# Picking table rows by one-hot products: the table split into two float32r parts, sources matched from SBUF, one group in 10 picked instead of one in 20

**Trace summary.** How to read it: one execution, slowest core, us unless ns; L and a number is a source line. 1 busy time by engine, 2 the same in 40 slices (tenths; PEclk the granted TensorE clock), 3 DMA queues, 4 the chain that set the end, 5 groups by cost and what they waited for, 6 DMA issues and landing times.

```text
span 2403.4 us, 48109 instructions
## 1 busy us (share of the span) xinstructions
PE 2132.1 (89%) x12449; PEld 1276.8 (53%) x12449; DVE 1749.5 (73%) x3479; ACT 830.9 (35%) x1280; POOL 1666.6 (69%) x1729
## 2 busy tenths in 40 slices
PE   5998998988989888989888888898897699999996
PEld 5544444444444444544444444444444488888883
DVE  6776767766767767767676777676766688888886
ACT  5322222222323222322222222232222255555554
POOL 5777777777777777777777777777777555555542
PEclk8999999999999999999999999999999699999997
DMA  7555555555545555555555555555555577777741
GB/s 190 172 176 159 176 163 172 172 163 163 176 158 177 176 159 173 166 159 177 171 163 163 172 169 171 159 176 176 160 168 164 186 257 252 252 252 254 244 165 54
DMA packets 176101, 429.80 MB, mean 179 GB/s; under 512 B 36954, under 2 KB 64986, under 8 KB 175911
## 3 DMA queue, kind: packets, MB, share of 16 engines
q1 hardware_dynamic: 128488, 330.91, 40.4%
q0 software_dynamic: 47136, 96.53, 15.5%
q10 hardware_dynamic: 288, 0.26, 0.0%
HBM read 318.71 MB, written 108.86 MB: 178 GB/s over the span
## 4 chain that ended last, share of the span: by engine, by line
POOL 56%; PE 22%; issue 19%; DMA 1%; DVE 1%; ACT 1%; DVEq 0%; POOLq 0%; SPq 0%; ACTq 0%
POOL edge_buf L623 55%; PE ps L843 8%; PE ps L832 8%; PE ps L853 2%; PE ps L796 1%; DMA edge_buf<-p_table,src_idx 1%; PE ps L907 1%; PE ps L773 0%; PE ps L908 0%; PE ps L788 0%; DVE edge_buf L1063 0%; PE ps L762 0%; DMA x_sb<-in_x 0%; ACT edge_buf L1048 0%; PE ps L770 0%
## 5 line engine op out<-in xcount | busy, mean ns | idle before, releaser
L623 POOL DMA_INDIRECT edge_buf<-p_table,src_idx x1473 | 1396.2, 948 | 459.0 <-issue 446.9
L796 PE MATMUL ps<-agg,x_sb 128*128 128x512 f32 x1862 | 877.8, 604 | 6.2 <-ACT edge_buf L974 6.2
L1139 DVE TENSOR_SCALAR agg<-ps,node_id 128x512 f32<-128x512 f32 x931 | 644.3, 743 | 2.1 <-ACT ps L980 2.1
L974 ACT ACTIVATE edge_buf<-ps,vecs 128x512 f32<-128x512 f32 x391 | 268.5, 687 | 1024.0 <-PE ps L773 1015.3
L1132 DVE TENSOR_TENSOR edge_buf<-edge_buf,ps 128x512 f32<-128x512 f32 x372 | 255.6, 687 | 442.8 <-PE ps L788 281.7
L796 PEld LDWEIGHTS ps<-agg,x_sb 128*128 128x128 f32 x1862 | 333.8, 195 | 292.6 <-issue 255.1
L773 PE MATMUL ps<-edge_buf,wT 128*128 128x512 f32 x744 | 414.5, 639 | 0.0
L788 PE MATMUL ps<-ident,edge_buf 128*128 128x128 f32 x1473 | 235.7, 283 | 195.5 <-DMA edge_buf<-p_table,src_idx 194.8
L788 PEld LDWEIGHTS ps<-ident,edge_buf 128*128 128x128 f32 x1473 | 174.0, 143 | 442.4 <-DMA edge_buf<-p_table,src_idx 347.1
L656 POOL TENSOR_SCALAR edge_buf<-edge_buf,bn_k 128x1024 f32<-128x1024 f32 x196 | 234.0, 1194 | 209.3 <-PE ps L832 194.8
L965 ACT ACTIVATE edge_buf<-ps 128x512 f32<-128x512 f32 x391 | 233.3, 597 | 298.8 <-PE ps L762 297.7
(11 more groups left out here) (104 smaller groups left out, 1068.3 us busy)
## 6 DMA issues: line engine op xcount, KB each, us to landing
edge_buf<-in_edge_attr SPq DMA_DIRECT2D x130, 768.0 KB
z_edges<-edge_buf SPq DMA_DIRECT2D x130, 768.0 KB
edge_buf<-z_edges SPq DMA_DIRECT2D x130, 768.0 KB, 4.3
win_rows<-p_table SPq DMA_DIRECT2D x1920, 0.5 KB
edge_buf<-p_table,src_idx POOLq DMA_INDIRECT x1473
agg<-in_src SPq DMA_DIRECT2D x19, 256.0 KB, 3.4
p_table<-x_sb SPq DMA_DIRECT2D x7, 448.0 KB, 2.8
agg<-inverse_counts SPq DMA_DIRECT2D x31, 101.0 KB, 4.6
```

The lines of the kernel that those rows point to most:

```text
L623: pool.indirect_dma_start(out=g_buf[0:rows, r % U, k * C:(k + 1) * C], out_offset=None, in_=p_dram[:, :], in_offset=bass.IndirectOffsetOnA ...
L796: pe.matmul(pick_bank, x_sb[:, a, :], node_hot[:, order % RING, :], start=(a == 0), stop=False).then_inc(node_hot_used, 1)
L974: act.activation(z_buf[:, n % EB, 0:edges], bank[:, 0:edges], ACT.Identity, bias=vecs[:, 5:6]).then_inc(saved, 1)
L1139: dve.tensor_scalar(node_hot[:, order % RING, :], src_bank, node_id[:, a:a + 1], None, ALU.is_equal).then_inc(node_hot_ready, 1)
```

**Starting point.**

| what | value |
|---|---|
| median of 3 runs | 2401.62 us |
| the profiled execution, its time | 2405.2 us |
| its span | 2403.4 us |
| TensorE busy | 2132.1 us, 89% of the span |
| VectorE busy | 1749.5 us, 73% |
| GpSimd busy | 1666.6 us, 69% |
| ScalarE busy | 830.9 us, 35% |
| GpSimd gather instructions | 1473, the last starts at 1883.4 us |
| mean granted TensorE clock | 0.969 of full speed |

**Task.**

```python
h = relu(layernorm(x))
e = concatenate([h[src], edge_attr], axis=1) @ w1.T + b1      # 200000 x 128
e = elu(batchnorm(e, bn1_w, bn1_b))
s = segment_sum(e, dst, 6250)
agg = s / maximum(cnt, 1)[:, None]
o = concatenate([h, agg], axis=1) @ w2.T + b2
out = x + elu(batchnorm(o, bn2_w, bn2_b))
```

**Patch.** The table is split, in the first 14 steps of the edge stage, into `p_high` (the upper bits, by a mask) and `p_low` (the rest), both float32r, in new places in SBUF; `x_sb` and part of `agg` are what they overlay. A one-hot block is now float32r too, and is multiplied by `p_high` and by `p_low`: two float32r products in place of one f32 product. The spread source numbers go to SBUF as int16 instead of to PSUM as f32, and the comparison reads them there. PICKED goes from every 20th group (19 in all) to every 10th from 24 (36 in all), and the ring from 10 to 5 one-hot matrices; three of these lie where `one_hot` is, whose clearing moves from the start to behind the last pick. The raw source numbers have one buffer instead of two, over `w1_sb` and `w2_sb`.

```diff
-GAP = 20
-RING = 10
+GAP = 10
+RING = 5
+HIGH_BITS = -4096
...
-    PICKED = range(GAP + 2, LOOPED, GAP)
+    SPLIT_STEPS = 2 * LTURNS
+    PICKED = range(SPLIT_STEPS + GAP, LOOPED, GAP)
...
-        node_hot = agg[:, 0, 0:RING * GE].rearrange("p (r e) -> p r e", e=GE)
-        src_all = agg[:, 0, RING * GE:(RING + 2) * GE].bitcast(I32).rearrange("p (r e) -> p r e", e=GE)
+        p_high = sb_over("p_high", x_base, [P, NT, C], F32R)
+        p_low = sb_over("p_low", agg_base, [P, NT, C], F32R)
+        src_16 = agg[:, 0, NT * C:NT * C + GE // 2].bitcast(I16)
...
+        node_hot_a = sb_over("node_hot_a", hot_base, [P, 3, GE], F32R)
+        node_hot_b = sb("node_hot_b", [P, RING - 3, GE], F32R)
+        high_now = sb_over("high_now", rest_base, [P, LC], F32)
...
                 pe.wait_ge(node_hot_ready, order + 1)
-                pe.matmul(pick_bank, x_sb[:, a, :], node_hot[:, order % RING, :],
-                          start=(a == 0), stop=False).then_inc(node_hot_used, 1)
+                if order == 0:
+                    pe.wait_ge(low_ready, LTURNS)
+                    pe.wait_ge(high_ready, LTURNS)
+                pe.matmul(pick_bank, p_high[:, a, :], node_hot[order % RING], start=(a == 0), stop=False)
+                last = pe.matmul(pick_bank, p_low[:, a, :], node_hot[order % RING], start=False, stop=False)
+                last.then_inc(node_hot_used, 1)
...
-                act.activation(src_bank.rearrange("p (k g) -> p k g", k=K),
-                               src_all[:, j % 2, :].rearrange("p (g k) -> p k g", k=K), ACT.Copy).then_inc(src_ready, 1)
+                act.activation(src_16.rearrange("p (k g) -> p k g", k=K),
+                               src_all.rearrange("p (g k) -> p k g", k=K), ACT.Copy).then_inc(src_ready, 1)
+
+            def split_high(i):
+
+                act.wait_ge(low_ready, i + 1)
+                act.wait_ge(p_out, 16 * LTURNS)
+                act.activation(p_high[:, i * LT:(i + 1) * LT, :].rearrange("p t c -> p (t c)"), high_now[:, :], ACT.Copy).then_inc(high_ready, 1)
...
                 wait(dve, node_hot_used, order - RING + 1)
-                dve.tensor_scalar(node_hot[:, order % RING, :], src_bank, node_id[:, a:a + 1], None, ALU.is_equal).then_inc(node_hot_ready, 1)
+                dve.tensor_scalar(node_hot[order % RING], src_16, node_id[:, a:a + 1], None, ALU.is_equal).then_inc(node_hot_ready, 1)
+
+            def split_low(i):
+
+                chunk = x_sb[:, i * LT:(i + 1) * LT, :].rearrange("p t c -> p (t c)")
+                wait(dve, high_ready, i)
+                dve.tensor_scalar(high_now[:, :].bitcast(I32), chunk.bitcast(I32), HIGH_BITS, None, ALU.bitwise_and).then_inc(high_masked, 1)
+                dve.wait_ge(high_masked, i + 1)
+                dve.tensor_tensor(p_low[:, i * LT:(i + 1) * LT, :].rearrange("p t c -> p (t c)"), chunk, high_now[:, :],
+                                  ALU.subtract).then_inc(low_ready, 1)
```

More of the change, by code:

```diff
@@ L22 @@
 F32 = mybir.dt.float32
+F32R = mybir.dt.float32r
 BF16 = mybir.dt.bfloat16
+I16 = mybir.dt.int16
 I32 = mybir.dt.int32
@@ L142, in sb, with sb_over, next_base @@
             return ctx.enter_context(nc.sbuf_tensor(name, shape, dt))
+        def sb_over(name, base, shape, dt):
+            return nc.alloc_sbuf_tensor_at(name, shape, dt, offset=base)
+        def next_base():
+            return -(-nc.sbuf_base // 32) * 32
         def sem(name):
@@ L155, in gnn_kernel @@
         iota = sb("iota", [P, SWIN])
-        w1_sb = sb("w1_sb", [P, 2 * C])
-        w2_sb = sb("w2_sb", [P, 2 * C])
+        w_all = sb("w_all", [P, 2, 2 * C])
+        w1_sb, w2_sb = w_all[:, 0, :], w_all[:, 1, :]
+        src_all = w_all[:, :, :].rearrange("p a b -> p (a b)").bitcast(I32)
         wT = sb("wT", [P, 4, C])
         vecs = sb("vecs", [P, 6])
+        x_base = next_base()
         x_sb = sb("x_sb", [P, NT, C])
         hT = sb("hT", [P, NP])
+        agg_base = next_base()
         agg = sb("agg", [P, 2, TABLE])
         agg_flat = agg[:, :, :].rearrange("p a n -> p (a n)")
-        node_hot = agg[:, 0, 0:RING * GE].rearrange("p (r e) -> p r e", e=GE)
-        src_all = agg[:, 0, RING * GE:(RING + 2) * GE].bitcast(I32).rearrange("p (r e) -> p r e", e=GE)
-        assert (RING + 2) * GE <= TABLE
+        LC = LT * P
+        p_high = sb_over("p_high", x_base, [P, NT, C], F32R)
+        p_low = sb_over("p_low", agg_base, [P, NT, C], F32R)
+        src_16 = agg[:, 0, NT * C:NT * C + GE // 2].bitcast(I16)
+        assert NT * C + GE // 2 <= TABLE
         node_id = sb("node_id", [P, NT])
@@ L199, in gnn_kernel @@
         hot_bf = sb("hot_bf", [P, NPS, K, WIN], BF16)
+        hot_base = next_base()
         one_hot = sb("one_hot", [P, NPS, 2, K, HALF])
+        node_hot_a = sb_over("node_hot_a", hot_base, [P, 3, GE], F32R)
+        rest_base = next_base()
+        node_hot_b = sb("node_hot_b", [P, RING - 3, GE], F32R)
+        high_now = sb_over("high_now", rest_base, [P, LC], F32)
+        node_hot = [node_hot_a[:, i, :] for i in range(3)] + [node_hot_b[:, i, :] for i in range(RING - 3)]
         win_rows = sb("win_rows", [P, 2, C])
@@ L269, in gnn_kernel @@
         picked_saved = sem("picked_saved")
-        src_row_in = [sem(f"src_row_in{b}") for b in range(2)]
+        src_row_in = sem("src_row_in")
+        high_ready = sem("high_ready")
+        high_masked = sem("high_masked")
+        low_ready = sem("low_ready")
         src_ready = sem("src_ready")
@@ L341, in gnn_kernel @@
         cnt_bank = ps[:, 6, 0:WIN]
-        src_bank = ps[:, 7, :]
         win_bank = [ps[:, 6 + b, :] for b in range(2)]
@@ L436, in load_sources @@
                 n = PICKED[j]
-                wait(sp, src_ready, j - 1)
-                sp.dma_start(src_all[:, j % 2, :], src[n * GE:(n + 1) * GE].partition_broadcast(P)).then_inc(src_row_in[j % 2], 16)
+                wait(sp, src_ready, j)
+                sp.dma_start(src_all, src[n * GE:(n + 1) * GE].partition_broadcast(P)).then_inc(src_row_in, 16)
             row_src = src[0:FULL * GE].rearrange("(g p k) -> g k p", p=P, k=K)
@@ L475, in _ @@
                     load_sources(0)
-                    load_sources(1)
-                for j in range(2, len(PICKED)):
-                    if (PICKED[j] - GAP) // H - 4 == c:
+                for j in range(1, len(PICKED)):
+                    if (PICKED[j] - GAP) // H - 1 == c:
                         load_sources(j)
@@ L924, in _ @@
         def _(act):
-            act.dma_start(w1_sb[:, :], w1).then_inc(w_in, 16)
-            act.dma_start(w2_sb[:, :], w2).then_inc(w_in, 16)
+            act.dma_start(w1_sb, w1).then_inc(w_in, 16)
+            act.dma_start(w2_sb, w2).then_inc(w_in, 16)
             def keep_indices(kept, first):
@@ L976, in spread_sources @@
             def spread_sources(j):
-                act.wait_ge(src_row_in[j % 2], 16 * (j // 2 + 1))
+                act.wait_ge(src_row_in, 16 * (j + 1))
                 wait(act, node_hot_ready, j * NT)
-                act.activation(src_bank.rearrange("p (k g) -> p k g", k=K),
-                               src_all[:, j % 2, :].rearrange("p (g k) -> p k g", k=K), ACT.Copy).then_inc(src_ready, 1)
+                act.activation(src_16.rearrange("p (k g) -> p k g", k=K),
[4 more added lines that the diff above has]
+                act.activation(p_high[:, i * LT:(i + 1) * LT, :].rearrange("p t c -> p (t c)"), high_now[:, :], ACT.Copy).then_inc(high_ready, 1)
             act.wait_ge(vec_in, 16 * 6)
@@ L988, in _ @@
                 keep_z(n)
+                if n < SPLIT_STEPS and n % 2 == 1:
+                    split_high(n // 2)
                 for j, g in enumerate(PICKED):
@@ L1109, in _ @@
             dve.memset(agg[:, 1, :], 0.0).then_inc(cnt_added, 1)
-            dve.memset(one_hot[:, :, :, :, :].rearrange("p n g k w -> p (n g k w)"), 0.0).then_inc(hot_cleared, 1)
-            dve.wait_ge(hot_cleared, 1)
             dve.wait_ge(base_in, 16)
@@ L1138, in match_nodes, with clear_one_hot @@
                 wait(dve, node_hot_used, order - RING + 1)
-                dve.tensor_scalar(node_hot[:, order % RING, :], src_bank, node_id[:, a:a + 1], None, ALU.is_equal).then_inc(node_hot_ready, 1)
+                dve.tensor_scalar(node_hot[order % RING], src_16, node_id[:, a:a + 1], None, ALU.is_equal).then_inc(node_hot_ready, 1)
[6 more added lines that the diff above has]
+                                  ALU.subtract).then_inc(low_ready, 1)
+            def clear_one_hot():
+                dve.wait_ge(node_hot_used, len(PICKED) * NT)
+                dve.memset(one_hot[:, :, :, :, :].rearrange("p n g k w -> p (n g k w)"), 0.0).then_inc(hot_cleared, 1)
             def clear_sums(part):
@@ L1186, in _ @@
                     statistics(n - 1)
+                if n < SPLIT_STEPS and n % 2 == 0:
+                    split_low(n // 2)
+                if n == LOOPED:
+                    clear_one_hot()
                 if n == LOOPED + 1:
@@ L1261, in _ @@
```

(1 more changed line is left out.)

**Predicted.** The prediction took GpSimd's gather issue to bound the edge stage. From 2402 us it subtracted 85 us for 68 fewer gathers and added 20 us for stalls, giving about 2335 us, range 2295 to 2480.

**Effect.** The edit cost 2.8% of the run time.

The changed kernel takes 2466.59 us (median of 4 runs, 2461.24 to 2475.28) against 2400.98 us before: the ratio is 1.0277, 95% interval [1.0246, 1.0308]. It is slower by about 66 us where about 67 us less was forecast (2335 against 2402).

What follows compares the result with a forecast made beforehand.

Steps and rivals of the forecast that it cites:

- a gather at 1.25 us from start to start: Edge stage: GpSimd issues one gather every 1.25 us and waits for nothing else, so a regular group costs 5.0 us.
- 85 us off the path, if GpSimd stays the bound: Edge stage: 17 more picked groups remove 68 gathers at 1.25 us each, saving 85 us.
- the strongest way to slower: Edge stage: quick SBUF matches and gathers obstruct each other, 0.15 us more per gather, about 2530 us; slower overall 0.31.
- the sum without contention: Whole kernel: 2402 us less 85 us for gathers, plus 20 us for stalls, about 2335 us.
- 482 expected: VectorE, edge stage: a 512-element comparison from SBUF with a scalar per partition was priced at 482 ns.
- Two float32r products: TensorE picks: each float32r product assumed to pass 512 columns once, so two cost half of f32's 0.94 us a block.
- Stalls from the fuller engines and the ring of 5: Edge stage: close fit and one step of ring slack were expected to take back 15 to 25 us.
- The loads of VectorE and TensorE per ten groups: Edge stage: VectorE about 41 us, TensorE 44 us less overlaps, to fit into GpSimd's about 45 us.
- 53 us for ten groups: Edge stage: at the old 743 ns per comparison VectorE would need 53 us and would bound.

**Why the prediction was wrong.**

**The main cause.** The change made the kernel 66 us slower because the comparison of source numbers with node numbers, moved from PSUM to SBUF, runs at a quick rate (493 ns for 512 elements instead of 743) and holds up the gathers of GpSimd, the engine that sets the pace. The mean gather went from 0.948 to 1.046 us; over 1405 gathers that is 137 us, more than the 85 us of the 68 gathers that picking saved. The +52 us that are left are the 51.7 us by which the last gather starts later. The kernel before with only this source moved to SBUF took 2458.56 us instead of 2400.46, its gathers 60.5 us longer in sum. The changed kernel with comparisons about as long, but from PSUM (over half of the edges, so that half of the picked rows are left out), took 2327.56 us, its gathers back at 0.95 us. With the sources left in SBUF but compared at the slow rate (736 ns instead of 493) the gathers were at 0.95 us too, so it is not the place of the sources alone. The slow rate came there by an added operand in PSUM; that the rate decides and not this operand is argued from other operations on SBUF alone, beside which gathers took 0.945 to 0.951 us, and was not run by itself.

**The step that failed.** The forecast took a gather at 1.25 us from start to start as a constant of GpSimd: "85 us off the path, if GpSimd stays the bound". GpSimd did stay the bound, but the gather became 1.36 us. The price had been read where no quick SBUF operation of VectorE ran beside a gather, and the change put 1764 of them there. The forecast named just this as the strongest way to slower, with 0.15 us a gather and 2530 us; it was 0.10 us. It stood as a rival outside the forecast's own sum, and even its 2530 us lay above the stated range of 2295 to 2480. The measured 2466.59 us lie within that range, but on the side that was given a chance of 0.31. What each comparison costs is 137 / 1764 = 0.08 us here and 60.5 / 931 = 0.065 us with the old picks, well under its 0.49 us. Many comparisons cost nothing: 909 of the 1405 gathers took 1 us or less. Why it is that much and not more was not shown.

By the Trainium skill, page "SBUF — State Buffer", section "SBUF: two separate sides", a VectorE operation in a two-port mode shuts GpSimd out of the port pair that they share, and GpSimd writes its DMA descriptors through it. The traces agree with the wait: a gather that started at 427.99 us into five comparisons in a row ended at 430.00, 0.12 us behind the last of them, after 2.01 us instead of 0.94, and beside operations with an operand in PSUM gathers did not lengthen. Of the 496 gathers over 1 us, 305 ended 0.105 to 0.135 us behind the end of a comparison. That the quick rate of the comparison is such a mode is inferred, and that it is the descriptors which wait is the Trainium skill's account; no run here shows ports or the inside of a gather.

**What was right.** The count of gathers, 68 fewer, and nearly the sum without contention: 2402 - 85 = 2317 us, and 2335 with 20 us for stalls, where the kernel with half-size comparisons from PSUM took 2327.56 us. That this is near 2335 is in part luck, since its 10 us over 2317 were not stalls: about 6 us are gathers at 0.952 us instead of 0.948, and 3.7 us lie behind the last gather. The comparison took 493 ns against 482 expected. Two float32r products were assumed to cost half of one f32 product: they started about 0.47 us apart per block, where a block of f32 took about 0.86.

**What was mis-sized beside it.** Stalls from the fuller engines and the ring of 5 were given 15 to 25 us. With comparisons from PSUM over half the edges, GpSimd waited 1.5 us for TensorE in 1200, so in the edge stage they cost next to nothing. The loads of VectorE and TensorE per ten groups were both taken about 2 us too high, since 400 us were counted as 80 groups, 20 per 100 us; one group in 20 is picked, so 20 groups take GpSimd 95 us. And VectorE was said to need 53 us for ten groups with 0.743 us comparisons; with the sources back in PSUM and nothing left out it needed 48.1. Of the 5 us, 1.8 are that count and 2.1 are that neighbouring comparisons overlap, so that each takes 0.70 us of its time; the rest was not traced. That kernel took 2428.2 us (one run): its gathers are short, but VectorE is busy 99% of the stage. The kernel with the sources in SBUF and the slow comparison, just as full, took 2427.76 us. So both homes of the sources lose at one group picked in ten: from SBUF at the quick rate GpSimd is held up, at the slow rate VectorE is full.

**What stays open.** With the sources in PSUM and one group in 20 picked, the split and the ring of 5 alone made the kernel 0.7% slower (2418.2 us against 2400.46), 5 us of it from one group less picked. The time from the last gather to the end is 520.0 us before and 525.8 us in the changed kernel. Which part of the change adds these few microseconds was not isolated. Nor is it known at which moments of its 0.94 us a gather can be held up.

**What to carry to other kernels.**

When an engine off the critical path gets a quicker form of an operation, ask what else may have to wait for the quick form. Where GpSimd issues indirect DMAs at full pace, price a VectorE tensor_scalar from SBUF to SBUF not by its own time alone but by the gathers that it stretches, and look at the longest and the mean gather after the change before anything else. Price an engine's load by its busy time per operation, not by an operation's duration, and divide it by the groups that the stretch really held.

**What the runs showed of the hardware that was not expected.**

- A gather of 128 rows took 0.94 to 0.96 us on average beside the other large VectorE operations of the edge stage (statistics, additions, one-hot blocks, comparisons at the slow rate), but beside comparisons of 512 elements at the quick rate 1.25 us when these fill its first 0.9 us, up to 2.01 us behind five in a row.
- A float32r product of 128x128 by 128x512 starts 0.23 us after the one before it (0.40 us in the record), its weight load of 0.19 us beside it; an f32 product takes two records 0.43 us apart.
- With one group in 20 picked by float32r products TensorE was busy 76% of 400 to 1600 us, and its mean granted clock there was 0.92 of full speed, so part of the stretch went at the lower of its two levels, 1.2 and 2.4 GHz. In the kernel before, with f32 products, it was busy 89% and the mean was 0.99. The gathers took 949 and 948 ns.
